# Tokens and first constants loaded ahead of the rest, expert regions cleared in slots 0 and 1, and fuller class-key and embedding products in a transformer tower with routed experts

**Profiler page.** How to read it: one execution, slowest core, us unless ns; L and a number is a source line. 1 busy time by engine, 2 the same in 40 slices (tenths; PEclk the granted TensorE clock), 3 DMA queues, 4 the chain that set the end, 5 groups by cost and what they waited for, 6 DMA issues and landing times. The chain is left out here.

```text
span 2507.1 us, 58018 instructions
## 1 busy us (share of the span) xinstructions
PE 2314.1 (92%) x18253; PEld 1282.5 (51%) x18253; DVE 1904.9 (76%) x3602; ACT 1573.8 (63%) x3212; POOL 826.7 (33%) x1142
## 2 busy tenths in 40 slices
PE   7899999999999999999999999999998599999992
PEld 3334444444444444444434444444444399999992
DVE  2778888888888887988878888888894266566565
ACT  1277777767677877677777777787776134434430
POOL 4032020425240212435120425231023455555652
PEclk8699999999999999999999999999999699999996
DMA  5332213131322212121213121221202134444446
GB/s 166 73 100 75 40 24 52 33 56 29 58 48 36 40 39 49 34 58 23 54 24 59 36 47 42 42 44 27 40 15 63 52 115 131 130 122 133 141 120 232
DMA packets 116542, 169.26 MB, mean 68 GB/s; under 512 B 32231, under 2 KB 68203, under 8 KB 116288
## 3 DMA queue, kind: packets, MB, share of 16 engines
q1 hardware_dynamic: 95488, 130.37, 23.0%
q0 software_dynamic: 20800, 35.67, 4.3%
HBM read 70.61 MB, written 60.04 MB: 52 GB/s over the span
## 5 line engine op out<-in xcount | busy, mean ns | idle before, releaser
L1094 DVE TENSOR_REDUCE mxu<-ps 128x1 f32<-128x1024 f32 x1024 | 1237.7, 1218 | 168.1 <-PE ps L573 158.3
L1015 ACT ACTIVATE pr<-ps 128x512 f32<-128x512 f32 x2048 | 1107.8, 594 | 331.9 <-PE ps L600 305.4
L573 PE MATMUL ps<-kst,qst 64*128 64x512 f32 x2048 | 781.0, 461 | 29.2 <-DVE mxu L1094 21.9
L600 PE MATMUL ps<-qst,kst 64*128 64x512 f32 x2048 | 792.3, 463 | 9.4 <-ACT pr L1015 5.2
L610 PE MATMUL psV<-pr,vt 128*32 128x256 f32 x8192 | 668.6, 399 | 0.1
L573 PEld LDWEIGHTS ps<-kst,qst 64*128 64x128 f32 x2048 | 318.5, 192 | 327.2 <-DVE mxu L1094 161.7
L600 PEld LDWEIGHTS ps<-qst,kst 64*128 64x128 f32 x2048 | 328.4, 189 | 40.3 <-ACT pr L1015 21.1
L610 PEld LDWEIGHTS psV<-pr,vt 128*32 128x32 f32 x8192 | 163.1, 109 | 352.6 <-issue 251.5
L1626 POOL TENSOR_TENSOR Ut<-vcb,Ut 128x128 f32<-128x128 f32 x128 | 53.1, 419 | 764.3 <-ACT Ut L913 764.0
L1738 POOL DMA_INDIRECT shares<-hb,oidx x256 | 256.6, 1003 | 83.5 <-issue 83.5
L886 PE MATMUL ps<-ctxT,pr 128*128 128x128 f32 x2048 | 240.2, 276 | 0.4 <-DMA ctxT<-in_w 0.2
(11 more groups left out here) (326 smaller groups left out, 2672.3 us busy)
## 6 DMA issues: line engine op xcount, KB each, us to landing
slots_in<-zero POOLq DMA_DIRECT2D x64, 264.0 KB, 3.9
N<-slots_in SPq DMA_DIRECT2D x64, 264.0 KB, 2.8
qst<-qh SPq DMA_DIRECT2D x256, 64.0 KB
kst<-kh SPq DMA_DIRECT2D x256, 64.0 KB
nT<-in_w SPq DMA_DIRECT2D x64, 256.0 KB, 2.9
ctxT<-in_w SPq DMA_DIRECT2D x64, 256.0 KB
shares<-zero POOLq DMA_DIRECT2D x36, 256.0 KB, 2.9
qst<-ql SPq DMA_DIRECT2D x128, 64.0 KB
```

Of the source, the lines that this page charges most:

```text
L573: pe_.matmul(ps[:, BANKS + 2 * (t % 2) + i, :], qst[half, h // 2, c * P:(c + 1) * P], kst[half, h // 2, 512 * i:512 * i + 512], start=True ...
L600: pe_.matmul(ps[:, z.bank((t, i)), :], kst[half, h // 2, c * P:(c + 1) * P], qst[half, h // 2, 512 * i:512 * i + 512], start=True, stop=Tr ...
L1015: act.activation(pr[:, t % 4, 512 * i:512 * i + 512], ps[:, z.bank((t, i)), :], ACT.Exp, scale=SCALE).then_inc(s["exp"], 1)
L1094: dve.tensor_reduce(mxu[:, w, h, c, 0:1], ps[:, first:first + 2, :].rearrange("p b s -> p (b s)"), AX_X, ALU.max).then_inc(s["p1u"], 1)
```

**Old kernel.**

| | before |
|---|---|
| median of 3 runs | 2504.97 us |
| the profiled execution: its own time, its span | 2508.84 us, 2507.1 us |
| TensorE busy, share of the span | 2314.1 us, 92% |
| TensorE weight loads | 1282.5 us, 51% |
| VectorE busy | 1904.9 us, 76% |
| ScalarE busy | 1573.8 us, 63% |
| GpSimd busy | 826.7 us, 33% |
| mean granted TensorE clock | 0.955 |

**Task.**

```python
B, S, D, F_IN, heads, C, E, F, TOPK = 8, 1024, 128, 29, 8, 16, 64, 512, 2     # float32
h = x.reshape(B, S, F_IN) @ W + position_code                 # embedding
h = concat([cls_tok for every batch, h], axis=1)              # 1025 tokens
h = h + attention_1(layernorm(h))                             # qkv with bias, 8 heads of 16, output product
h = h + ffn(layernorm(h)):
    x1 = layernorm(x, ln1);  x = x + attention_2(x1)          # no bias
    x2 = layernorm(x, ln2)                                    # 8200 tokens
    gates, experts = top_k(softmax(x2 @ wr), 2)               # 64 experts, 512 slots each
    buf[expert, slot] = x2;  y = gelu(buf @ w1 + b1) @ w2 + b2
    return x + sum over the 2 choices of gate * y[expert, slot]
```

**Patch.** The first loads on the queue are now the position code, the tokens, the embedding's weights, the class token and five constants, counted by a semaphore of their own (`early`); the other 20 constants follow and are waited for later. Only the clears that these need stand ahead on VectorE; the others follow the first statistics. ScalarE does one exponential on a dummy at the start. The opening run of `warm` products has 8 instead of 40. The 64 regions are cleared four per head in slots 0 and 1, none in the prologue. The embedding's operands have 128 rows (29 filled, the rest zero) instead of 29, and the `ck` product streams its 16 columns four times (64 columns, of which the reduction reads the first 16).

```diff
-WARM = {"start": 40, "e0": 2, "e1": 40, ...
+CK_COLS = 64
+WARM = {"start": 8, "e0": 2, "e1": 40, ...
-CLEARED_0, CLEARED_1 = 6, 26
-        tokw = sb("tokw", [F_IN, D])
+        tokw = sb("tokw", [P, D])
-        xT = sb("xT", [F_IN, S])
+        xT = sb("xT", [P, S])
+        atick = sb("atick", [P, 1])
...
-        CONSTS = 27
+        EARLY_CONSTS, CONSTS = 7, 20
...
@@ block.sync @@
+            early = [(ident[:, :], ident_d), (wq[:, 0, :], wq1), (wk[:, 0, :], wk1), (bq[:, :], bq1), (bk[:, :], bk1)]
...
+            sp.dma_start(pe_t[:, :, :], pe).then_inc(s["early"], 16)
+            sp.wait_ge(s["clear"], 1)
+            sp.dma_start(xT[0:F_IN, :], x[:, 0:S]).then_inc(s["x"], 16)
+            sp.dma_start(tokw[0:F_IN, :], tokW).then_inc(s["early"], 16)
+            sp.dma_start(clst[0:1, :], cls_tok).then_inc(s["cls"], 16)
+            for dst, src in early:
+                sp.dma_start(dst, src).then_inc(s["early"], 16)
             for dst, src in loads:
                 sp.dma_start(dst, src).then_inc(s["const"], 16)
-            sp.wait_ge(s["clear"], 1)
-            sp.dma_start(clst[0:1, :], cls_tok).then_inc(s["cls"], 16)
-            sp.dma_start(xT[:, :], x[:, 0:S]).then_inc(s["x"], 16)
...
@@ block.tensor @@
                 elif name == "ck":
                     pe_.wait_ge(s["bd"], j + 1)
+                    keys = bdp[:, 1, :, :].rearrange("p i h -> p (i h)").unsqueeze(1).broadcast_to(
+                        [P, CK_COLS // (2 * H), 2 * H])
                     for c in range(NC):
-                        o = psX[:, 2 * c * H:2 * (c + 1) * H]
+                        o = psX[:, CK_COLS * c:CK_COLS * (c + 1)]
                         cs = slice(c * P, (c + 1) * P)
-                        pe_.matmul(o, qh[:, cs], bdp[:, 1, :, :].rearrange("p i h -> p (i h)"), start=True,
+                        pe_.matmul(o, qh[:, cs], keys, start=True,
                                    stop=False)
-                        mm = pe_.matmul(o, ql[:, cs], bdp[:, 1, :, :].rearrange("p i h -> p (i h)"), start=False,
+                        mm = pe_.matmul(o, ql[:, cs], keys, start=False,
                                         stop=True)
...
-            pe_.wait_ge(s["clear"], 2)
+            pe_.wait_ge(s["clear"], 1)
             warm(WARM["start"], psM)
-            pe_.wait_ge(s["const"], 16 * CONSTS)
-            pe_.wait_ge(s["init"], 3)
+            pe_.wait_ge(s["early"], 16 * EARLY_CONSTS)
             for name in EMBED + PREPARE:
+                if name == "ntc":
+                    pe_.wait_ge(s["const"], 16 * CONSTS)
+                    pe_.wait_ge(s["init"], 3)
                 prepare(z, name)
                 warm(WARM.get(name, 0), psM)
...
@@ block.scalar @@
-            act.wait_ge(s["const"], 16 * CONSTS)
+            act.wait_ge(s["clear"], 1)
+            act.activation(atick[:, :], atick[:, :], ACT.Exp)
+            act.wait_ge(s["early"], 16 * EARLY_CONSTS)
...
@@ block.vector @@
-            dve.memset(zero[:, :], 0.0)
-            dve.memset(clst[:, :], 0.0).then_inc(s["clear"], 1)
-            dve.memset(ones_bf[:, :], 1.0)
...
-            dve.memset(vt[:, :, :, :, :], 0.0).then_inc(s["clear"], 1)
...
-            dve.memset(mT[:, :, :].bitcast(F32), -1.0).then_inc(s["init"], 1)
-            dve.wait_ge(s["const"], 16 * CONSTS)
+            dve.memset(tokw[:, :], 0.0)
+            dve.memset(xT[:, :], 0.0)
+            dve.memset(clst[:, :], 0.0)
+            dve.memset(atick[:, :], 0.0)
+            dve.memset(ones_bf[:, :], 1.0).then_inc(s["clear"], 1)
+            dve.wait_ge(s["early"], 16 * EARLY_CONSTS)
             dve.wait_ge(s["cls"], 16)
...
                 elif name == "ck":
-                    dve.tensor_reduce(mxu[:, w, :, :, 1], psX[:, 0:2 * NC * H].rearrange(
-                        "p (c i h) -> p h c i", i=2, h=H), AX_X, ALU.add).then_inc(s["xfree"], 1)
+                    dve.tensor_reduce(mxu[:, w, :, :, 1], psX.rearrange(
+                        "p (c r i h) -> p r h c i", c=NC, i=2, h=H)[:, 0], AX_X, ALU.add).then_inc(s["xfree"], 1)
...
-            for name in EMBED + STATISTICS + DVE_PREPARE:
+            for name in EMBED + STATISTICS:
+                prepare(z, name, qlink)
+            dve.memset(mT[:, :, :].bitcast(F32), -1.0).then_inc(s["init"], 1)
+            dve.memset(zero[:, :], 0.0)
...
+            dve.memset(vt[:, :, :, :, :], 0.0).then_inc(s["clear"], 1)
...
+            dve.wait_ge(s["const"], 16 * CONSTS)
+            for name in DVE_PREPARE:
                 prepare(z, name, qlink)
...
@@ block.gpsimd @@
-            pool.memset(kst[:, :, :].bitcast(F32), 0.0).then_inc(s["init"], 1)
-            pool.memset(qst[:, :, :].bitcast(F32), 0.0).then_inc(s["init"], 1)
...
+            pool.memset(kst[:, :, :].bitcast(F32), 0.0).then_inc(s["init"], 1)
+            pool.memset(qst[:, :, :].bitcast(F32), 0.0).then_inc(s["init"], 1)
             pool.wait_ge(s["consts"], 5)
-            pool.wait_ge(s["clear"], 1)
-            pool.wait_ge(s["const"], 16 * CONSTS)
...
                 norm(count)
+                if z.start:
+                    pool.wait_ge(s["const"], 16 * CONSTS)
...
-                    if not z.prev:
-
-                        rest = E - CLEARED_0 - CLEARED_1
-                        clear_slots(E - rest + h * rest // H, E - rest + (h + 1) * rest // H)
+                    if not z.prev or (z.done and z.k == 1):
+                        part = h + (H if z.prev else 0)
+                        clear_slots(part * E // (2 * H), (part + 1) * E // (2 * H))
...
-                if not z.prev:
+                if z.prev and z.done and z.k == 1:
                     pool.wait_ge(s["zeroed"], 16 * E)
...
-            pool.wait_ge(s["x"], 16)
-            clear_slots(0, CLEARED_0)
             norm_next(Outside(-1))
-            clear_slots(CLEARED_0, CLEARED_0 + CLEARED_1)
+            pool.wait_ge(s["clear"], 2)
```

More of the change, by code:

```diff
@@ L44 @@
 LAG = 2
+CK_COLS = 64
 FIRST_CHUNKS = 4
-WARM = {"start": 40, "e0": 2, "e1": 40, "nt0": 2, "nt1": 2, "q0": 4, "k0": 4, "q1": 4, "k1": 4, "ntc": 1, "qc": 4,
+WARM = {"start": 8, "e0": 2, "e1": 40, "nt0": 2, "nt1": 2, "q0": 4, "k0": 4, "q1": 4, "k1": 4, "ntc": 1, "qc": 4,
         "vc": 1, "v0": 2, "v1": 2, "cq0": 2, "cq1": 18, "pt": 1, "co": 1}
 CLS_ROWS = 16
-CLEARED_0, CLEARED_1 = 6, 26
 ROW = D + 4
@@ L346, in __init__ @@
                 self.number = z.bank(name)
-        names = """const clear minus cls init zeroed attended x
+        names = """const early clear minus cls init zeroed attended x
             xfull xfree stk0 stk1 stk2 stk3 mrow0 mrow1 p1 p1u mr p2 exp av avs pd pe ut
@@ L395, in _ @@
         def _(sp):
-            loads = [(ident[:, :], ident_d), (headmask[:, :], headmask_d), (headmaskT[:, :], headmaskT_d),
-                     (iota1[:, :], iota_d), (valid[:, :], valid_d), (pe_t[:, :, :], pe), (tokw[:, :], tokW),
-                     (wq[:, 0, :], wq1), (wk[:, 0, :], wk1), (wv[:, 0, :], wv1), (wo[:, 0, :], wo1),
+            early = [(ident[:, :], ident_d), (wq[:, 0, :], wq1), (wk[:, 0, :], wk1), (bq[:, :], bq1), (bk[:, :], bk1)]
+            loads = [(headmask[:, :], headmask_d), (headmaskT[:, :], headmaskT_d), (iota1[:, :], iota_d),
+                     (valid[:, :], valid_d), (wv[:, 0, :], wv1), (wo[:, 0, :], wo1),
                      (wq[:, 1, :], wq2), (wk[:, 1, :], wk2), (wv[:, 1, :], wv2), (wo[:, 1, :], wo2),
-                     (bq[:, :], bq1), (bk[:, :], bk1), (bv[:, :], bv1),
-                     (bo[:, :], bo1.broadcast_to([P, D])), (g1[:, :], ln1g), (c1[:, :], ln1b),
+                     (bv[:, :], bv1), (bo[:, :], bo1.broadcast_to([P, D])), (g1[:, :], ln1g), (c1[:, :], ln1b),
                      (g2[:, :], ln2g.broadcast_to([P, D])), (c2[:, :], ln2b.broadcast_to([P, D])),
                      (wrt[:, :], wr), (lower[:, :], lower_d), (b1t[:, :, :], b1), (token[:, :], token_d)]
-            assert len(loads) == CONSTS
+            assert (len(early) + 2, len(loads)) == (EARLY_CONSTS, CONSTS)
+            sp.dma_start(pe_t[:, :, :], pe).then_inc(s["early"], 16)
[5 more added lines that the diff above has]
+                sp.dma_start(dst, src).then_inc(s["early"], 16)
             for dst, src in loads:
                 sp.dma_start(dst, src).then_inc(s["const"], 16)
-            sp.wait_ge(s["clear"], 1)
-            sp.dma_start(clst[0:1, :], cls_tok).then_inc(s["cls"], 16)
-            sp.dma_start(xT[:, :], x[:, 0:S]).then_inc(s["x"], 16)
             sp.wait_ge(s["init"], 3)
@@ L416, in load_tokens @@
             def load_tokens(b):
-                sp.dma_start(xT[:, :], x[:, bass.ds(b * S, S)]).then_inc(s["x"], 16)
+                sp.dma_start(xT[0:F_IN, :], x[:, bass.ds(b * S, S)]).then_inc(s["x"], 16)
             def stack(p, z=None):
@@ L1040, in _ @@
             for name in ACT_PREPARE:
+                if name == "ntc":
+                    act.wait_ge(s["const"], 16 * CONSTS)
                 prepare(z, name)
@@ L1071, in _ @@
```

(28 more changed lines are left out.)

**Forecast.** The first batch's tokens were taken to bound the start, and TensorE the slots. Start -11, class-key product -9, embedding -2 and clears +3 sum to -19 us, so 2486 us, range 2469 to 2499 us.

**Effect.** Faster: a run takes 0.72% less time than it did.

The change makes the kernel faster: 2491.27 us (median of 8 runs, 2486.98 to 2496.12) against 2509.05 us (median of 8, 2503.22 to 2514.93). The ratio is 0.9928, 95% interval 0.9911 to 0.9945, which is 18 us less (14 to 22).

A forecast was written before the change was run, and what follows sets the result against it.

The forecast's parts named there:

- The start: Prologue: tokens second on the queue, embedding at about 10 us instead of 20.80, all work behind moves up: 10 to 11 us.
- ScalarE's table load: At the start: it leaves, but gains almost nothing, as the 40 warm products (11.14 us) end just when transposes begin.
- The class-key product: In the slots: four times the columns should prevent some of about nine clock dips, about 1.7 us each; 9 us gained.
- The embedding: Behind embeddings, where the clock is 0.50 for 4 us: added zero rows may spare a few such stretches; 2 us gained.
- The wider product's own price: Class-key product in the slots: more columns cost at most 0.4 us a slot, probably hidden behind its weight loads.
- The clears in slot 1: Slot 1 takes over 32 clears and may get slot 0's 2.19 us stacked-key wait, slow clock behind; 3 us charged.
- priced a clock dip at half its length: In the slots: a 4 us window at clock 0.57 behind the class-key product costs about 1.7 us of half speed.

**Why the prediction came out right, and which terms were off.**

The prediction was 2486 us, -19 us by a sum of four terms; measured were 2491.27 us, 18 us less (14 to 22) than the kernel before, which took 2509.05 us in 8 executions instead of the 2504.97 us of the first 3. The main cause of the outcome is the granted clock: with the fuller class-key and embedding products alone, the kernel before became 12 us faster (ratio 0.9953, 0.9933 to 0.9973); with the whole change the time at 1.2 GHz in the slots fell from 85.0 to 23.8 us. The earlier start with the clears' new places gave 8 us alone (ratio 0.9968, 0.9953 to 0.9984). That the sum came within 1 us is in part luck. Between the two traces the start gave 7.6 us instead of 11, the class-key products 10.7 instead of 9 and the embeddings 4.4 instead of 2; the 3 us for the clears were charged for a wait that did not come; and 2.3 us were lost to slow stretches at slot ends, which no term had.

- **The start: -11 us forecast.** The chain was read rightly: the tokens had waited behind 27 constants, and all of the serial chain moved up. The embedding was expected at 10 us and came at 11.95, because its wait ended with the last of the early constants, whose issue alone took 1.48 us; its first eight products took 2.07 us instead of 1.12. The first scores begin 9.66 us earlier. Then 2.05 us went back: the clock, at 1.2 GHz through the first maxima, rose 8.4 us into slot 0 instead of 3.5 us into it, a cost that the sum did not have. That ScalarE's table load would gain nothing, because 40 warm products end just as the transposes begin, held: they end at 26.29 us, the transposes start at 26.13, and ScalarE had started on the normalized tokens at 24.32.
- **The class-key product: -9 us forecast, with some of nine dips prevented at 1.7 us each.** A dip is a stretch at 1.2 GHz. The mechanism was right, both sizes were off and made up for each other. Not some but all nine dips in slots 1 to 14 went, which gave 10.7 us between the two traces. A tenth, in slot 0 at a wait for a transfer, went too, but it is not this product's: three of the four traces with the fuller product have it. With the product at 16 columns again and all else changed, 10 of 15 products had a dip, slot 0's among them, and the kernel was 8 us slower than the changed one by the ratios (0.9960 against 0.9928, whose intervals overlap by a hair). But a dip cost less than forecast: a stretch of 3.4 us at 1.2 GHz made its eight steps 0.6 to 1.3 us longer, not 1.7. TensorE's products of one step, where they follow one another without a gap, took 1.23 us at the full clock and 2.16 us at 1.2 GHz, which is less than twice; by this, 3.4 us at 1.2 GHz cost about 1.5 us (an estimate). That it was still less is probably because TensorE is not alone in setting the step: VectorE's reduction takes 1.217 us in each. No run tests this.
- **The embedding: -2 us forecast.** All six dips behind embeddings in the slots went (the seventh embedding, in slot 0, had none), worth 4.4 us between the two traces. With 29 rows again and all else changed, all six were back, the steps there were 7.0 us longer, and the kernel measured 4.5 us slower by the ratios (0.9946, 0.9925 to 0.9967, which overlaps the changed kernel's 0.9911 to 0.9945). "May spare a few" was too careful.
- **The wider product's own price: at most 0.4 us a slot, probably hidden.** It was hidden: the product's 16 parts took 1.95 us before and 1.97 us after, and in the five slots where neither trace has a dip, the eight steps with the product in them grew by 0.02 us at most (13.27 to 13.29 us).
- **The clears in slot 1: +3 us, for a wait for a stacked key with a slow clock behind it.** That wait did not come: up to 360 us the changed kernel waits once for a stacked key, 1.8 us in slot 0, where the kernel before waits 2.2 us. Steps grew by 3.5 us over slots 0 to 2, but this is not shown to be the clears' price: with the same clears and both products narrow again, all of it but 0.4 us was gone, and the largest part, 1.9 us in slot 0, stands only in the trace that lacks that slot's dip, right behind the 2.7 us which this gave. With 32 clears back in the start the ratio was 0.9923 (0.9907 to 0.9940), no difference. The start then became 4.8 us longer, because the issues on SyncE's queue took up to 2.2 us instead of 0.6 while the clears were under way; 2.0 us of it came back in slot 0, where the clock rose earlier. So the 9.66 us at the start need the move of the clears, without which the first scores began only 4.9 us earlier than before. The sum had the move as a price alone, and as a price it should have been near zero.

The prediction priced a clock dip at half its length. The Trainium skill, "TensorE: Matmul & The Clock Gate", Terms, gives the same: the penalty is the throttled time times one less the clock's share. By it the 61.2 us (85.0 - 23.8) that the slots no longer spend at 1.2 GHz would be worth 30.6 us, an estimate; the steps show some 15.5 us (10.7 + 2.7 + 4.4 - 2.3), so here the page's figure is an upper bound.

**What to carry to other kernels.**

Where TensorE's clock falls behind a short, thin product in an otherwise dense stream, fill that product with work whose result nobody reads, as long as the steps around it do not grow: look at the granted clock just behind each kind of product, not at its mean. Price a dip by the length of the steps in it against the same steps without one, since another engine may pace them. Moving background transfers out of a serial start can pay even where no engine waits for them, since they can slow the issues on another queue; look for what they delay in the old place and in the new before the sum takes either side.

**What the runs showed of the hardware that was not expected.**

Rows of zeros counted. With operands of 29 rows, 6 of the 7 embeddings in the slots were followed by 1.2 GHz (all but slot 0's), both in the kernel before and in the run with only the embedding narrowed again. With 99 further rows of zeros none of the 7 was, in any of the five traces that have them, though the products stream the same columns.

New slow stretches came at slot ends, 3 before and 6 after, behind the class token's small last products and TensorE's waits for VectorE; a stretch of 3.4 us there made eight steps 1.3 to 1.4 us longer. After the change, windows of one:

```profile
1004.00:1008.00 4.00, 3.02 (x23) 1.63 (x20) 3.86 (x11) 1.96 (x5) 1.15 (x2) 0.99 0.00 1
1008.00:1012.00 4.00, 4.00 (x26) 1.24 (x24) 2.89 (x5) 2.32 (x5) 2.88 (x3) 0.58 0.57 97
```

They came in every run (3 to 6), not always at the same slots; why was not tried.

The clears slowed another engine's queue. While 32 of them were under way in the start, SyncE's issues of the stacked keys and queries took up to 2.2 us each, against some 0.6 us in the changed kernel's start, which has none; the kernel before, with its 32 in the start, shows up to 2.1 us.
